# Windowed attention ahead of a top-1 mixture of experts: another order of TensorE's and ScalarE's work in the attention loop

### What does this kernel compute?

```python
# x: (8, 512, 128) f32; 16 heads of 8; window 32; 8 routing classes, 7 experts, hidden 512
def attn(x, W_qkv, b_qkv, W_out, b_out):
    q, k, v = split_heads(x @ W_qkv + b_qkv)
    scores = q @ k.T / sqrt(8)
    scores = where((diff < 0) | (diff >= 32), -inf, scores)   # diff = i - j
    out = softmax(scores) @ v
    return merge_heads(out) @ W_out + b_out

x = x + attn(layernorm(x), W_qkv, b_qkv, W_out, b_out)
x = x + ffn(layernorm(x))   # top-1 of 7 experts by a softmax router, and a shared expert
```

### Which lines change?

On TensorE the values of both tiles of the previous pair now run at once, directly behind the scores. Then comes one job: the transposition of the next sequence's input in a turn with `h = 0`, its queries in a turn with `h = 1`. Both subtractions follow, then the output projection of pair `p - 2`, then keys or values, then the scores. Before, the projection came first, the values and the subtractions alternated by tile, and the transposition and the queries stood behind the subtractions. On ScalarE the eviction of the job's bank now goes ahead of the exponentials, and the projection's eviction behind them. The projection uses `psA` instead of `psB`, for all pairs but the last four. On VectorE the second layer norm's statistics are taken one pair later, up to turn 10; from turn 11 on they stand at the end of the turn.

```diff
+    LATER = 12
...
         def projected(p):
             if p < NP - 3:
-                return psB[:, 0 : TPP * D].rearrange("p (t d) -> p t d", d=D)
+                bank = psA if p < NP - 4 else psB
+                return bank[:, 0 : TPP * D].rearrange("p (t d) -> p t d", d=D)
             return psO[:, :, OPC : OPC + D]
...
# ScalarE, pair(p)
+                if n < B and h == 1:
+                    evict_q(n, odd, first=n < 2)
+                elif n < B and p > 0:
+                    evict_xnT(n)
+                exponentials(p, 0)
+                if p == 0:
+                    evict_xnT(n)
+                exponentials(p, 1)
+                if n < B and h == 1:
+                    evict_v(n, odd)
                 if 2 <= p < NP - 1:
                     evict_proj(p - 2)
-                exponentials(p, 0)
-                if p in (0, 2):
-                    evict_xnT(n)
-                exponentials(p, 1)
                 if n < B and h == 0:
                     evict_k(n, odd)
-                    evict_q(n, odd, first=n < 2)
-                elif n < B:
-                    evict_v(n, odd)
-                    if n + 1 < B and n > 1:
-                        evict_xnT(n + 1)
...
# VectorE
-                if 1 < p < NP - 1:
-                    moments_after(p - 2)
+                if 2 < p < LATER:
+                    moments_after(p - 3)
...
+                if LATER - 1 <= p < NP - 1:
+                    moments_after(p - 2)
...
# TensorE: the bank waits follow the new places, and then the loop
+                if p > 0:
+                    weigh_values(p - 1, 0)
+                    weigh_values(p - 1, 1)
+                if p == 0:
+                    shift_scores(p, 0)
+                if n == B:
+                    turn_rows(2 * h + 1)
+                elif h == 0:
+                    turn_x(n)
+                else:
+                    queries(n)
+                if p > 0:
+                    shift_scores(p, 0)
+                shift_scores(p, 1)
                 if 2 <= p < NP - 1:
                     project(p - 2)
-                if n == B:
-                    turn_rows(2 * h + 1)
-                if p > 0:
-                    weigh_values(p - 1, 0)
-                shift_scores(p, 0)
-                if p in (0, 2):
-                    turn_x(n)
-                if p > 0:
-                    weigh_values(p - 1, 1)
-                shift_scores(p, 1)
                 if n < B and h == 0:
                     keys(n)
                 elif n < B:
                     values(n)
                 if p >= NP - 3:
                     turn_rows(2 * (p - NP + 3))
-                elif h == 1 and p > 1:
-                    turn_x(n + 1)
-                elif h == 0 and p > 0:
-                    queries(n)
                 if p >= NP - 2:
                     project(p - 1)
                 if p + 1 < NP:
                     scores(p + 1)
-                if p == 0:
-                    queries(n)
```

More of the change, by code:

```diff
@@ L1248, in turn_x @@
                     pe.wait_ge(q_ready, n)
+                if n > 2:
+                    pe.wait_ge(proj_ready, (n - 1) * PPB - 2)
                 for k in range(TPB):
@@ L1254, in queries @@
                 pe.wait_ge(xnT_ready, n + 1)
+                if n > 1:
+                    pe.wait_ge(proj_ready, n * PPB - 3)
                 mm(psA[:, :], wqk_sb[:, 0, :], xnT[:, :], start=True, stop=True).then_inc(q_done, 1)
@@ L1264, in keys @@
                     pe.wait_ge(v_ready, n - 1)
-                    pe.wait_ge(proj_ready, n * PPB - 3)
                 mm(psB[:, :], wqk_sb[:, 1, :], xnT[:, :], start=True, stop=True).then_inc(k_done, 1)
@@ L1270, in values @@
                     pe.wait_ge(k_ready, n + 1)
-                if n > 1:
-                    pe.wait_ge(proj_ready, n * PPB - 2)
                 bank = psO[:, 1, :] if n == 0 else psB[:, :]
@@ L1345, in project @@
                 pe.wait_ge(ot_done, p + 1)
-                if p < NP - 3:
-                    b, h = divmod(p + 1, PPB)
+                if p < NP - 4:
+                    b, h = divmod(p + 2, PPB)
                     if h == 0:
-                        pe.wait_ge(k_ready, b + 2)
+                        pe.wait_ge(xnT_ready, b + 2)
                     else:
-                        pe.wait_ge(v_ready, b + 1)
+                        pe.wait_ge(q_ready, b + 2)
+                elif p == NP - 4:
+                    pe.wait_ge(v_ready, B - 1)
                 for t in range(TPP):
@@ L1392, in turn_rows @@
                     pe.wait_ge(q_ready, B)
+                    pe.wait_ge(proj_ready, NP - 4)
                 elif b < B - 1:
```

### Where does the old version spend its time?

The page is one execution under the profiler, slowest core; times in us unless marked ns, Lnnn a source line. Parts: engine busy times, 40 slices in busy tenths (PEclk is TensorE's granted clock), DMA queues, the critical chain, the costliest instruction groups (busy, mean ns, idle before and its releaser), DMA issues. The chain is left out here.

```text
span 337.5 us, 12333 instructions
## 1 busy us (share of the span) xinstructions
PE 310.9 (92%) x4962; PEld 257.5 (76%) x4962; DVE 203.8 (60%) x418; ACT 162.9 (48%) x268; POOL 161.2 (48%) x263
## 2 busy tenths in 40 slices
PE   8899999998989999999845899999999999999993
PEld 8646656575655766688733788898999999999992
DVE  6699998897889996768320434343444444444442
ACT  3344554454445756737201122543666666666630
POOL 7797686543257538102775044444233334333345
PEclk9999999999999999999955699999999999999998
DMA  8952322423233230993122011133233333333321
GB/s 200 346 142 52 94 65 76 116 54 100 48 90 77 80 85 30 397 326 90 50 104 96 0 66 64 64 61 64 62 67 79 72 71 73 66 73 81 81 64 24
DMA packets 53529, 32.49 MB, mean 96 GB/s; under 512 B 26448, under 2 KB 47700, under 8 KB 53474
## 3 DMA queue, kind: packets, MB, share of 16 engines
q1 hardware_dynamic: 48992, 23.18, 27.9%
q0 software_dynamic: 2880, 6.43, 5.4%
q10 hardware_dynamic: 1602, 2.10, 2.0%
HBM read 13.72 MB, written 11.95 MB: 76 GB/s over the span
## 5 line engine op out<-in xcount | busy, mean ns | idle before, releaser
L639 POOL DMA_INDIRECT out<-y,xn_base x38 | 37.4, 983 | 64.9 <-DVE y L1219 64.0
L1209 DVE TENSOR_TENSOR Pr<-psS,PT 128x512 f32<-128x512 f32 x38 | 26.3, 692 | 45.3 <-issue 24.6
L1034 DVE TENSOR_TENSOR hT<-psS,PT 128x512 f32<-128x512 f32 x32 | 22.3, 698 | 43.6 <-remote 17.4
L723 ACT ACTIVATE Pr<-psS 128x1024 f32<-128x1024 f32 x32 | 32.8, 1026 | 28.8 <-PE psS L1317 28.8
L805 ACT ACTIVATE PT<-psS 128x512 f32<-128x512 f32 x32 | 19.1, 598 | 56.7 <-PE psS L1451 35.8
L1567 PE MATMUL psS<-xT,taken 128*128 128x128 f32 x304 | 40.2, 275 | 0.0
L1573 PE MATMUL psS<-xT,taken 128*128 128x128 f32 x304 | 40.2, 275 | 0.0
L883 DVE TENSOR_REDUCE row_max<-psS 128x16 fp32r<-128x1024 f32 x32 | 37.7, 1219 | 3.4 <-PE psS L1305 3.3
L938 DVE STREAM_TRANSPOSE PT<-Pr 128x1024 f32<-128x1024 f32 x32 | 37.4, 1206 | 0.0
L1567 PEld LDWEIGHTS psS<-xT,taken 128*128 128x128 f32 x304 | 37.1, 192 | 0.3 <-issue 0.2
L1573 PEld LDWEIGHTS psS<-xT,taken 128*128 128x128 f32 x304 | 37.0, 192 | 0.0
(11 more groups left out here) (203 smaller groups left out, 592.6 us busy)
## 6 DMA issues: line engine op xcount, KB each, us to landing
sorted_rows<-pad_rows SPq DMA_DIRECT2D x9, 528.0 KB, 5.5
xn_base<-sorted_rows SPq DMA_DIRECT2D x38, 66.0 KB, 2.0
xs<-sorted_rows SPq DMA_DIRECT2D x152, 16.0 KB
rows<-in_L_attn_x SPq DMA_DIRECT2D x8, 256.0 KB, 5.8
VD_even<-V SPq DMA_DIRECT2D x28, 72.0 KB
VD_odd<-V SPq DMA_DIRECT2D x28, 72.0 KB
gate_sb<-in_L_ffn_w_gate ACTq DMA_DIRECT2D x1, 1792.0 KB, 12.2
Kx<-K SPq DMA_DIRECT2D x28, 64.0 KB
```

What stands on the lines that cost most here:

```text
L639: pool.indirect_dma_start(out=out_list, out_offset=bass.IndirectOffsetOnAxis(tok_u[:, r, :], 0), in_=y[:, r, :], in_offset=None, bounds_ch ...
L723: nc.scalar.activation(Pr[:, half, :], psS[:, half, :], ACT.Exp, scale=SCALE).then_inc(exp_done, 1)
L1209: nc.vector.tensor_tensor(hs[:, r % 2, :], psS[:, r % 2, 0:512], sg[:, r % 2, :], ALU.mult).then_inc(eh_done, 1)
```

### What were the times without the change?

| | before |
|---|---|
| median of 3 runs | 342.86 us |
| the profiled execution | 339.24 us, span 337.5 us |
| busy TensorE, weight load, VectorE, ScalarE, GpSimd | 310.9, 257.5, 203.8, 162.9, 161.2 us |
| the 40.3 us from 53.0 to 93.3 us (three sequences): TensorE, VectorE, ScalarE busy | 37.88, 35.35, 20.13 us |

### What was expected?

No single engine bounds the attention loop; a chain from scores through two exponentials closes each turn. Two turns go from 13.33 to about 13.85 us, about +3 us over some six sequences; forecast 345.5 us, range 339.5 to 349.5 us.

### Faster or slower?

Change in run time: +3.0%.

The changed kernel is slower: 351.14 us as the median of ten runs (348.27 to 353.18), against 340.05 us for the kernel before in its ten. The ratio is 1.0296, with a 95% interval from 1.0245 to 1.0347. The forecast was 345.5 us. Medians here leave out runs more than 1.5% above the fastest of the same kernel; one of these, of the kernel before with half of its value matmuls, took 731.45 us.

A forecast was written before the change was run, and what follows sets the result against it.

The forecast's parts named there:

- The chain as the limit of a turn: Attention loop: scores, maxima, subtraction and two exponentials close each turn; an `h = 1` turn goes from 6.52 to about 7.2 us.
- The even turns (`h = 0`): Attention-loop turns with the transposition as job, the queries gone from their end: from 6.81 to about 6.65 us.
- the longer chain: Attention loop: values and job before the first subtraction, eviction before the first exponential; about +3 us over some six sequences.
- The way to the other side: Attention loop: joining saves TensorE over 0.5 us a turn, queries pass faster; about 339.5 us; faster by over 1%: chance 0.22.
- The tail taken as even: Loop's end: the forecast took the start and the tail of the loop as even, adding no time for them.

### Why was the prediction wrong?

**Main cause of the outcome.** The change made the kernel 11 us slower (ratio 1.030), mostly because TensorE ran out of instructions. Directly behind the scores it now has 256 instructions of values that pass in about 1.4 us, and in nine of 15 turns it halts in their midst, in two more just behind them, mostly for 0.9 to 2 us. Such halts in the loop came to 12.6 us in the changed kernel and 3.1 us before: 9.5 of the 12.1 us that the profiled span grew. That they come from the instruction stream was shown by 16 more small matmuls ahead of the loop, with which the halts stood exactly 16 weight loads earlier in the runs of values. The trace of the changed kernel shows the supply itself: each of its 11 halts ended 1.2 to 1.5 us after a packet of 16,384 bytes of the instruction queue had landed. That their removal removes most of the loss was shown by leaving out half of the value matmuls: the changed kernel fell by 14.6 us to 336.6 us, the kernel before by only 6.5 us to 333.5 us, and about 3 of 11 us were left between them.

**The chain as the limit of a turn: right for the odd turns (`h = 1`).** The prediction followed values, job, eviction, two exponentials and the next scores, and gave a turn with queries 7.2 us. Where nothing halted it took 7.19 us. The exactness is in part luck: the first exponential began 3.27 us into the turn, not 3.1 us, and both exponentials together took 1.93 us, not the 2.05 us of the forecast.

**The even turns (`h = 0`): over-sized.** They were to take 6.65 us. One with a halt of about 0.9 us took 7.28 us (from 76.82 to 84.10 us), so about 6.4 us without. Two terms were too large: the exponentials ran back to back in 1.95 us, not 2.05 us, and from their end to the next values it took 1.84 us (82.19 to 84.03 us), where the forecast's terms leave 1.98 us. With 7.19 and 6.4 us, two turns take about 13.6 us against 13.33 us, and the chain costs about 2 us over the seven pairs of turns of the loop, not 3 us. This is an estimate from those turns; no run measured the chain by itself.

**The step that failed: the longer chain, about +3 us, as the whole sum.** The supply of TensorE's instructions had no term in it, that is, a price of nothing; in the profiled executions it came to 9.5 us. The prediction priced the joined values at 0.68 us a tile, which the runs without a halt bear out (1.40 to 1.48 us for both), and asked which engine or wait would then end the turn. It did not ask whether instructions could be supplied at that density. The kernel before had given the warning: a run of its values halted for 1.1 us, on nothing that the profile named. There, projection, values and subtractions alternated, so 254 instructions seldom passed in under 3 us: of all stretches of 127 weight loads in the loop 9% did, against 25% in the changed kernel. The sum had a slip beside this: 342.86 us and 3 us make 345.9 us, not 345.5 us.

**The way to the other side: it pulled the wrong way.** It held that joining the values would save TensorE the gaps at the switches, bring turns near a limit of 6.4 us by VectorE, and end near 339.5 us; no row shows that limit (VectorE was busy 35.35 us in six turns, 5.9 us each). With the join alone (both tiles' values at once, the rest where it was) in the kernel before, the time was 345.3 us (ratio 1.012, interval 1.006 to 1.018), with halts of 10.9 us in the profiled execution. The changed kernel's profiled span is 4.2 us longer than that one's, and 1.7 us of this are halts. That its halts are longer because the projection no longer stands between scores and values, so that both form one dense stretch, was not tried by itself; it fits that with the job put between the values of the two tiles the changed kernel took 347.8 us, with halts of 8.1 us.

**The tail taken as even: it was not.** The projection in the queries' bank makes the turning of rows in turn 13 (their transposition in TensorE) wait until its eviction, queued behind the exponentials, is done: TensorE stood for 1.0 us, and VectorE stood idle for 1.38 us ahead of its next maximum. The prediction did not look at who uses `psA` last. Undoing this alone was not tried.

**What stays open.** Halts (+9.5 us), chain (about +2 us) and the wait in turn 13 (about +1 us) sum to 12.5 us against the 11.3 us that the loop lost. The rest may be waits that the kernel before had and the changed one has not: there TensorE waited 1.1 us for a transfer of values and 1.3 us for VectorE in the loop, here 0.3 and 0.2 us. How the time of a supply depends on the other transfers was not separated.

### What carries over to other kernels?

Before small matmuls are joined to one run, count TensorE's instructions (each fp32 matmul of the scores and values here is two weight loads and two matmuls in the trace) and ask in what time 254 of them pass: in this kernel the supply of the next ones mostly took 2.7 to 3.9 us, and a block that passed sooner met a halt. Work of few instructions and long duration between the dense runs covers a part of the supply: with the job between the values of the two tiles halts fell from 12.6 to 8.1 us. A gap inside a run without waits that the trace puts down to "issue" is to be located by its distance in instructions to the next such gap.

### What did the runs show of the hardware?

TensorE's instructions came in blocks: the halts shown lie 254 weight loads and as many matmuls apart, 508 recorded instructions, which is two blocks of 254. (The closest two, which ended at 87.56 and 94.32 us, lie one block apart.) The instruction queue in the profile fits this; its row on the page of the changed kernel (packets, MB, share):

```profile
q8 instruction: 40, 0.66, 0.8%
```

In the trace each of these packets has 16,384 bytes, and TensorE's 9924 recorded instructions make 248 a packet. Each of the 11 halts ended 1.2 to 1.5 us after one of them had landed: that for the halt until 102.72 us began at 100.39 us and took 0.98 us. The Trainium skill, in Runtime: NRT & Kernel Launch, section Instruction fetch mechanics, has instructions refilled in blocks of 16 KiB, which are 256 instructions, while the current one executes; the trace agrees, with 16,384 bytes a packet and 254 recorded instructions a block. The same section calls the cost of crossing a block mostly hidden. Here the measurement differs, and decides: mostly 0.9 to 2.0 us at a crossing where the block before had passed quickly.

The supply time can be read by counting 127 weight loads back from a halt, to the block boundary before it. The boundary ahead of the halt that ended at 102.72 us was passed at 98.96 us, within the scores, and that ahead of the one at 112.22 us at 108.35 us: 3.8 and 3.9 us. For ten of the changed kernel's halts this interval was 2.7 to 3.9 us. One, at 94.32 us, ended 6.8 us behind the boundary before it. Its packet began only at 91.86 us, 4.3 us behind that boundary, and took 1.05 us, so the delay lay ahead of the transfer and not in it; why was not settled.
